# Scan layer of a four-layer kernel: side work placed anew over the 16 steps, own slots for B, and the last column of each state copied by ScalarE

## The edit

1. The last column of each state (`carry`), which must be kept before the state is overwritten by its product with C, is copied by ScalarE behind the next step's decays, and no longer multiplied by ones on GpSimd.
2. B and C rows get tiles of their own. B is loaded five steps ahead and C four; each step issues four DMAs of one row where it issued two of two rows.
3. `spread_loaded` is one semaphore for each block, and each consumer waits for its own block.
4. Softplus is taken in two parts, block 0 and blocks 1 and 2.
5. The side work moves to other steps on every engine. The transposes and first projection of a chunk are done at the end of the chunk two before it; each block product (`to_dx`) stands inside the scan, between its blocks 1 and 2; the spreads go out at i = 9, 10, 11 in place of 11, 12, 13; the output projections stand at i = 8 and 12 in place of 13 and 14; the sums of odd pairs move from even to odd steps.

```diff
@@ sync
             def body(n, first, last):
                 for i in range(N):
-                    if i == 7 and not last:
-                        store_bc(n + 1)
...
                     if i < N - C_SLOTS:
-                        sp.wait_ge(part_ready, n * N + i + 1)
-                        load_bc(n, i + C_SLOTS)
+                        load_c(n, i + C_SLOTS)
                     elif not last:
-                        sp.wait_ge(part_ready, n * N + i + 1)
-                        load_bc(n + 1, i + C_SLOTS - N)
-                    if i in (11, 12, 13) and not last:
-                        spread_out(n + 1, i - 11)
-                    if i == 14 and not first:
+                        load_c(n + 1, i + C_SLOTS - N)
+                    if i < N - C_SLOTS - 1:
+                        load_b(n, i + C_SLOTS + 1)
+                    elif not last:
+                        load_b(n + 1, i + C_SLOTS + 1 - N)
+                    if i == 5 and not last:
+                        store_bc(n + 1)
+                    if i in (9, 10, 11) and not last:
+                        spread_out(n + 1, i - 9)
+                    if i == 13 and not first:
                         store(n - 1)
@@ vector
                 if i == 0:
-                    dve.wait_ge(spread_loaded, (n + 1) * REPS * 16)
+                    for j in range(DVE_J):
+                        dve.wait_ge(spread_loaded[j], (n + 1) * SPREADS)
...
                 for j in range(JB):
                     if j == DVE_J:
+                        if i in (10, 11, 12) and prepare:
+                            to_dx(n + 1, i - 10)
                         dve.wait_ge(inflow_2_ready, u + 1)
...
-                    if i == 11 and not last:
-                        to_dx(n + 1, 0)
-                    if i == 12 and not last:
-                        to_dx(n + 1, 1)
-                        to_dx(n + 1, 2)
+                    if i == 8 and not first:
+                        to_result(n - 1, 0)
                     if i == 13 and not first:
-                        to_result(n - 1, 0)
-                    if i == 14 and not first:
                         to_result(n - 1, 1)
@@ scalar
+            def save_carry(n, i):
+                act.wait_ge(state_ready, (n * N + i + 1) * JB)
+                settle(act)
+                s_.copy(carry[:, 1, i, :], state[:, i % STATES, :, T - 1]).then_inc(carry_saved, 1)
...
             def body(n, first, last):
                 for i in range(N):
+                    if not last:
+                        if i == 0:
+                            to_raw(n + 1, 0)
+                        if i == 2:
+                            to_raw(n + 1, 3)
+                        if i == 4:
+                            to_raw(n + 1, 5)
+                        if i == 6:
+                            to_dbc(n + 1)
+                        if i == 7:
+                            to_v(n + 1, 1)
+                        if i == 8:
+                            to_e(n + 1, BLOCKS_1_2, 2)
+                        if i == 9:
+                            to_back(n + 1, BLOCK_0, 1)
+                    if i == 15 and more:
+                        to_u(n + 2, 1)
                     if i < N - 2:
                         copy_b(n, i + 2)
                     elif not last:
                         copy_b(n + 1, i + 2 - N)
...
+                    if i in (10, 11, 12) and not last:
+                        to_delta(n + 1, i - 10)
                     if i < N - 1:
                         decay_of(n, i + 1)
                     elif not last:
                         decay_of(n + 1, 0)
+                    save_carry(n, i)
+                    if not last:
+                        if i == 0:
+                            to_raw(n + 1, 1)
+                        if i == 1:
+                            to_raw(n + 1, 2)
+                        if i == 3:
+                            to_raw(n + 1, 4)
+                        if i == 4:
+                            silus(n + 1)
+                        if i == 6:
+                            to_v(n + 1, 0)
+                        if i == 7:
+                            to_v(n + 1, 2)
+                            to_e(n + 1, BLOCK_0, 1)
+                        if i == 8:
+                            to_log(n + 1, BLOCK_0, 1)
+                        if i == 9:
+                            to_log(n + 1, BLOCKS_1_2, 2)
+                        if i == 10:
+                            to_back(n + 1, BLOCKS_1_2, 2)
+                    if i == 10 and more:
+                        guess_root(n + 2)
+                    if i == 12 and more:
+                        normalize(n + 2)
+                    if i == 14 and more:
+                        to_u(n + 2, 0)
@@ gpsimd
-                    pool.wait_ge(state_ready, (u + 1) * JB)
-                    g_.tensor_tensor(carry[:, 1, i, :], state[:, i % STATES, :, T - 1], ones[:],
-                                     ALU.mult).then_inc(carry_saved, 1)
                     pool.wait_ge(carry_saved, u + 1)
                     settle(pool)
...
-                    if i == 13 and more:
+                    if i == 10 and more:
                         refine(n + 2)
@@ tensor
             def sum_delta(m, j):
+                pe.wait_ge(terms_ready, m * 2 + min(j, 1) + 1)
...
                 for i in range(N):
+                    if not last:
+                        if i == 0:
+                            project_in(n + 1, 1)
+                            project_in(n + 1, 2)
+                        if i == 1:
+                            project_in(n + 1, 3)
+                    if i == 1 and not first:
+                        accumulate(n - 1, N // 2 - 1)
...
                     if i == 4:
                         skip(n)
-                    if i % 2 == 0 and i >= 4:
-                        accumulate(n, i // 2 - 2)
-                    elif i % 2 == 0 and not first:
-                        accumulate(n - 1, N // 2 - 2 + i // 2)
+                        accumulate(n, 0)
...
+                    if i in (9, 10, 11) and not last:
+                        if i == 9 and not first:
+                            pe.wait_ge(result_ready, n * 2 + 1)
+                        sum_delta(n + 1, i - 9)
+                    if i in (5, 7, 9, 11, 13):
+                        accumulate(n, (i - 3) // 2)
...
+                    if i == 14 and more:
+                        transpose(n + 2, 0)
+                        transpose(n + 2, 1)
+                    if i == 15:
+                        accumulate(n, N // 2 - 2)
+                        if more:
+                            project_in(n + 2, 0)
```

More of the change, by code:

```diff
@@ L792, in mamba_layer @@
     DVE_J = 2
-    REPS = 4 * JB
+    SPREADS = 4 * 16
     SEED = 2
+    BLOCK_0, BLOCKS_1_2 = slice(0, 1), slice(1, JB)
     x_c = x.rearrange("b h w c -> (b h w) c").rearrange("(g p i) c -> g p i c", p=128, i=PER)
@@ L875, in mamba_layer @@
         bc_stored = sem("bc_stored")
-        bc_loaded = [sem(f"bc{s}_loaded") for s in range(C_SLOTS)]
+        b_loaded = [sem(f"b{s}_loaded") for s in range(C_SLOTS)]
+        c_loaded = [sem(f"c{s}_loaded") for s in range(C_SLOTS)]
         v_summed = sem("v_summed")
@@ L884, in mamba_layer @@
         dx_ready = sem("dx_ready")
-        spread_loaded = sem("spread_loaded")
+        spread_loaded = [sem(f"spread{j}_loaded") for j in range(JB)]
         b_copied = sem("b_copied")
@@ L973, in store_bc, with row_of, load_b, load_c @@
                              ).then_inc(bc_stored, 16)
-            def load_bc(m, i):
+            def row_of(m, i, first, q):
+                at = first + i % 2 * N + i // 2 * 2 + q
+                return bc_rows[bass.ds(m % 2, 1)].rearrange("s r t -> (s r) t")[at:at + 1, :].to_broadcast([64, T])
+            def load_b(m, i):
                 for q in range(2):
[L978 to L981, removed]
+                    sp.dma_start(b_all[64 * q:64 * q + 64, i % C_SLOTS, :], row_of(m, i, 0, q)
+                                 ).then_inc(b_loaded[i % C_SLOTS], 16)
+            def load_c(m, i):
+                for q in range(2):
+                    sp.dma_start(c_all[64 * q:64 * q + 64, i % C_SLOTS, :], row_of(m, i, 2 * N, q)
+                                 ).then_inc(c_loaded[i % C_SLOTS], 16)
             def spread_out(m, j):
@@ L997, in _ @@
             for i in range(C_SLOTS):
-                load_bc(0, i)
+                load_b(0, i)
+                load_c(0, i)
             for j in range(JB):
                 spread_out(0, j)
+            sp.wait_ge(b_copied, 1)
+            sp.wait_ge(inflow_2_ready, 1)
+            load_b(0, C_SLOTS)
             def body(n, first, last):
                 for i in range(N):
-                    if i == 7 and not last:
-                        store_bc(n + 1)
-                    if i == N - C_SLOTS and not last:
+                    if i == N - C_SLOTS - 1 and not last:
```

(113 more changed lines are left out.)

42 lines of the change are left out of this document (5 added, 37 removed).

## What the kernel has to compute

```python
def _mamba(u, W_in, conv_w, conv_b, W_x, W_dt, b_dt, A_log, D, W_out):
    xz = jnp.einsum('blc,ec->ble', u, W_in)
    xs, z = jnp.split(xz, 2, axis=-1)
    xp = jnp.pad(xs, ((0, 0), (d_conv - 1, 0), (0, 0)))
    xc = sum((xp[:, k:k + L, :] * conv_w[:, k] for k in range(d_conv))) + conv_b
    xc = jax.nn.silu(xc)
    dbc = jnp.einsum('bld,ed->ble', xc, W_x)
    dt = dbc[..., :dt_rank]
    Bm = dbc[..., dt_rank:dt_rank + d_state]
    Cm = dbc[..., dt_rank + d_state:]
    delta = jax.nn.softplus(jnp.einsum('blr,dr->bld', dt, W_dt) + b_dt)
    A = -jnp.exp(A_log)
    dA = jnp.exp(delta[..., None] * A)
    dBu = delta[..., None] * Bm[:, :, None, :] * xc[..., None]
    def step(h, inp):
        dA_t, dBu_t, C_t = inp
        h = dA_t * h + dBu_t
        y = jnp.einsum('bdn,bn->bd', h, C_t)
        return (h, y)
    ...
    y = jnp.swapaxes(ys, 0, 1) + xc * D
    y = y * jax.nn.silu(z)
    return jnp.einsum('bld,cd->blc', y, W_out)
```

## The kernel as it stood

| | before |
|---|---|
| median of 3 runs | 12874.56 us (12859.74 to 12915.95) |
| the profiled execution | 12913.63 us, span 12911.8 us |
| busy, whole span | PE 71%, DVE 59%, ACT 46%, POOL 44%, PEld 39% |
| scans L1084 (VectorE) | x3072, 1266 ns each |
| product with C L1349 (GpSimd) | x1024, 3437 ns each |
| decays L1225 (ScalarE) | x3072, 680 ns each |
| loads of B and C, L980 | x2048, 256 KB each, 4.1 us to landing |
| spreads, L988 | x768, 256 KB each, 5.0 us to landing |

### Its profile

One profiled execution on the slowest core, in us unless ns is written; L12 is line 12 of the kernel. 1 busy time (PEld: TensorE's weight loads), 2 busy tenths in 40 slices (PEclk: granted clock), 3 DMA queues, 4 the chain that ended last, 5 costly groups with the idle time before them and its releaser, 6 DMA issues. The chain is left out here.

```text
span 12911.8 us, 156608 instructions
## 1 busy us (share of the span) xinstructions
PE 9142.2 (71%) x43276; PEld 5069.1 (39%) x43276; DVE 7588.9 (59%) x11084; ACT 5936.0 (46%) x9766; POOL 5717.4 (44%) x4357
## 2 busy tenths in 40 slices
PE   8999999999965566666666666666666666666555
PEld 6777777777743222222222222222222222222233
DVE  3232223232269566666666666666666666666699
ACT  2323223232345455555555555555555555555455
POOL 0000000000023366666666666666666666666633
PEclk9989899898976677777777777777777777777766
DMA  1011010101112233333333333333333333333322
GB/s 31 15 19 24 15 29 15 29 15 20 19 57 79 75 98 106 96 103 104 97 104 102 99 104 98 103 105 95 105 101 100 106 98 102 105 96 105 93 80 77
DMA packets 726855, 975.93 MB, mean 76 GB/s; under 512 B 263089, under 2 KB 362162, under 8 KB 726802
## 3 DMA queue, kind: packets, MB, share of 16 engines
q1 hardware_dynamic: 726802, 975.35, 28.0%
HBM read 664.74 MB, written 109.05 MB: 60 GB/s over the span
## 5 line engine op out<-in xcount | busy, mean ns | idle before, releaser
L1084 DVE TENSOR_TENSOR_SCAN mamba_state<-mamba_ps,mamba_carry,mamba_inflow 128x512 f32<-128x512 f32 x3072 | 3717.7, 1266 | 1390.7 <-ACT mamba_ps L1225 626.4
L1349 POOL TENSOR_TENSOR mamba_state<-mamba_state,mamba_bc_all 128x1536 f32<-128x1536 f32 x1024 | 3519.9, 3437 | 188.2 <-POOL mamba_carry L1344 188.2
L1225 ACT ACTIVATE mamba_ps<-mamba_spread,mamba_a_neg 128x512 f32 (+1 forms) x3072 | 1953.1, 680 | 513.5 <-DVE mamba_state L1084 512.8
L379 POOL COPY conv_staged<-conv_wide 64x480 f32 x320 | 184.8, 580 | 3386.1 <-PE conv_ps L399 1703.5
L1070 DVE TENSOR_TENSOR mamba_inflow<-mamba_spread,mamba_ps 128x1024 f32<-128x1024 f32 x1024 | 1246.7, 1218 | 652.6 <-DMA mamba_spread<-mamba_raw 540.0
L1438 PE MATMUL mamba_ps<-mamba_state,mamba_fold 128*64 128x512 f32 x6144 | 1569.0, 654 | 50.6 <-POOL mamba_state L1349 50.6
L1328 POOL TENSOR_TENSOR mamba_inflow<-mamba_spread,mamba_bc_all 128x512 f32<-128x512 f32 x1024 | 1298.2, 1268 | 231.2 <-DMA mamba_spread<-mamba_raw 231.2
L1425 PE MATMUL mamba_ps<-mamba_raw,mamba_ident 128*128 128x512 f32 x768 | 581.4, 849 | 1046.5 <-ACT mamba_back L1205 603.3
L1344 POOL TENSOR_TENSOR mamba_carry<-mamba_state,mamba_ones 128x3 f32<-128x3 f32 x1024 | 199.4, 195 | 2321.6 <-DVE mamba_state L1084 2313.7
L420 PE MATMUL conv_ps<-conv_w_sq,conv_square 128*100 128x96 f32 x9600 | 1112.8, 252 | 0.0
L320 ACT ACTIVATE conv_square<-conv_ps 128x500 f32<-128x500 f32 x960 | 563.6, 587 | 1079.4 <-PE conv_ps L408 1079.4
(11 more groups left out here) (131 smaller groups left out, 14199.5 us busy)
## 6 DMA issues: line engine op xcount, KB each, us to landing
mamba_bc_all<-bc_rows SPq DMA_DIRECT2D x2048, 256.0 KB, 4.1
mamba_spread<-mamba_raw SPq DMA_DIRECT2D x768, 256.0 KB, 5.0
mlp_tok<-x SPq DMA_DIRECT2D x256, 192.0 KB, 2.4
conv_normed<-in_x SPq DMA_DIRECT2D x16, 1536.0 KB, 16.7
conv_image<-in_x SPq DMA_DIRECT2D x16, 1536.0 KB, 10.1
x<-conv_image SPq DMA_DIRECT2D x16, 1536.0 KB, 9.4
x<-mlp_tok SPq DMA_DIRECT2D x128, 192.0 KB, 1.9
mamba_tok<-x SPq DMA_DIRECT2D x128, 192.0 KB, 3.3
```

The lines of the kernel that those rows point to most:

```text
L1084: v.tensor_tensor_scan(state[:, i % STATES, j, :], ps[:, DECAY_BANK + j, :], inflow[:, i % 2, j, :], start, ALU.mult, ALU.add).then_inc(st ...
L1225: ins = s_.activation(ps[:, DECAY_BANK + j, :], spread_of(n, i % 2, 0)[:, j, :], ACT.Exp, scale=a_neg[:, j, i // 2:i // 2 + 1])
L1349: g_.tensor_tensor(state[:, i % STATES, :, :], state[:, i % STATES, :, :], bc_all[:, i % C_SLOTS, 1, :].unsqueeze(1).to_broadcast([128, JB ...
```

## Forecast, written ahead of the run

No engine is full; VectorE waits 40 us of each 122.8 us chunk, mostly on the chain preparing the next chunk. Gains of 22.4 us a chunk, 64 times, 1430 us, give about 11440, said as 11400 us, 8 in 10 between 10950 and 11900.

## On the chip

The edit saved 9.9% of the run time.

The changed kernel takes 11620.96 us (median of 4 runs, 11616.0 to 11625.16), the kernel before beside it 12895.26 us. The ratio is 0.9014, 95% interval 0.8988 to 0.9040: 1274 us less. The first rows are the page of the changed kernel, the engines and then the 40 slices of the span.

What follows compares the result with a forecast made beforehand.

Steps and rivals of the forecast that it cites:

- Spreads: VectorE's wait before its inflows for the spread blocks, 8.4 us a chunk, counted as gone with spreads about two steps sooner.
- Sums of the chunk before: VectorE's wait before its scans for the sums of the chunk before, 4.0 us a chunk, counted as gone.
- The term that was mis-sized: VectorE's waits around the deltas and the decays, about 25 us a chunk, of which 10 were counted as gone.
- What was said to stay: Second and third delta still follow through TensorE and ScalarE; activation pair with table loads stays whole between decays; no size.
- The column copied by ScalarE: GpSimd loses 0.2 us a step of copying plus a gap; not the limit, so little gain; ScalarE gains as much work.
- the doubled issues of B and C: B and C loads become twice as many DMA issues, priced at nothing.
- The rival of the prediction: GpSimd's product waits for ScalarE's copy; with denser ScalarE order, 0.5 us on 1024 steps, about 13390 us; slower 0.04.

## Afterwards

### Why the prediction was right

It forecast 11400 us, 10950 to 11900, and a gain with a chance of 0.94. The kernel took 11621 us, against 12895 before (ratio 0.9014, interval 0.8988 to 0.9040). The sum was 22.4 us a chunk; one chunk read in each trace lost 20.5 us (122.8 to 102.3), and VectorE's waits, taken over some 30 chunks, fell by 19.7 (39.0 to 19.3). Where a part is said below to be worth so many us, it was put back alone into the changed kernel, and the worth is the difference of the two ratios to the kernel before, times 12895 us.

**The main cause.** Half of the gain comes from where the three deltas of the next chunk and their block products stand among the 16 steps. With them alone put back to their old places the changed kernel took 12276 us (ratio 0.9498 and not 0.9014), worth 624 of the 1274 us. ScalarE's timeline of the kernel before shows the old order:

```profile
8066.14 0.58 ACT L1209 COPY mamba_raw<-mamba_ps 128x512 f32<-128x512 f32 x1 [5.25 <-PE mamba_ps L1425]
...
8079.30 0.58 ACT L1209 COPY mamba_raw<-mamba_ps 128x512 f32<-128x512 f32 x1 [10.27 <-PE mamba_ps L1425]
```

ScalarE had to copy two deltas ahead of one group of decays, with a block product on VectorE and a sum of four terms on TensorE between the copies (5.25 us of standing), and the third sum waited for a block product that stood behind the scan which those decays feed (10.27 us). In the changed order one delta falls to each step, and each block product stands inside the scan, so TensorE can sum the next delta while VectorE scans. Around the products VectorE waits 4.4 us in a chunk of the changed kernel, and 15.0 with the deltas put back. The new steps and the place inside the scan were put back together, so their shares stay open.

**Spreads: right.** The prediction counted 8.4 us a chunk for the wait at a chunk's start as gone, and it is gone. Moving the spreads alone back in the DMA queue cost 307 us (4.8 us a chunk), with waits of 6.7 us: the second block's spread left 16.1 us and the third's 17.8 us after their data were ready. The issues stand in one queue in program order, behind loads that wait for GpSimd.

**Sums of the chunk before: right.** 4.0 us a chunk was counted as gone; 0.6 us is left, before the gating. With the transposes and input projections alone put back to their old steps, 4.5 us a chunk returned and the time rose 175 us.

**The term that was mis-sized.** Of the waits around deltas and decays, about 25 us a chunk, 10 were counted as gone. The waits before scans for decays, and before block products, themselves fell from 24.9 to 7.4 us, but 9.6 us came up in new places: VectorE's inflows now wait 9.3 us a chunk, 8.0 of them for ScalarE's copy of B (at most 1.7 before), and the output projections are waited for (2.0 us, none before). Net 7.9 us gone. Much of ScalarE's side work stood between its copy of B and its decays, and now stands ahead of the copy, so its lateness shows up there and no longer only before the scan. A run fits this: with the transposes and input projections put back, so that ScalarE's copies for the projections stand behind the copy of B again, the wait for it was 3.5 us a chunk. The mechanism was right and the size off: 2.1 us too much in each of 64 chunks is 134 us, and the 0.6 us left of the sums 38 us more, close to the 160 us by which the summed gain (1434 us) was above the measured one (1274). The other 61 of the 221 us over the forecast are the rounding of the forecast (41) and the base, 12895 us and not 12875 (20).

That the sum came so close is in part luck: the new waits had no term in it, and neither had the earlier loads of B, which worked the other way (below).

**What was said to stay did stay.** ScalarE's timeline of the changed kernel:

```profile
8035.29 1.28 ACT L1197 ACT_TABLE_LOAD   x1 [1.38 <-PE mamba_ps L1467]
8036.58 1.48 ACT L1197 ACTIVATE mamba_xc<-mamba_raw 128x1536 f32<-128x1536 f32 x1
8037.97 1.47 ACT L1198 ACTIVATE mamba_gate<-mamba_raw 128x1536 f32 x1
8039.46 1.28 ACT L1200 ACT_TABLE_LOAD   x1
8040.75 0.59 ACT L1236 COPY mamba_ps<-mamba_b_all 128x512 f32<-128x512 f32 x1
```

From 8035.29 to 8040.75 it is taken up with the two activations and two table loads, and VectorE waits 3.55 us for the copy behind them and 0.78 us for the decays. The 1.38 us of idleness ahead of them is a wait for TensorE's products with D: one chunk later it is 1.98 us, and in the kernel before, where those products are done in time, there is next to none (0.6 us ahead of 33 loads). The Trainium skill, on the page "ScalarE: Activation LUTs", section "What ACT_TABLE_LOAD costs", puts a load at about 1283 ns, which these rows confirm. It adds a drain of 1380 ns to every switch, which they don't show: the activation starts 1.29 us after the first load, and the second load starts as the activation ahead of it ends. The second delta is the other wait that stayed, 4.2 us. Its sum starts at 8075.36, as soon as ScalarE has made the last piece of softplus for blocks 1 and 2:

```profile
8074.25 1.05 ACT L1226 ACTIVATE mamba_back<-mamba_back 128x1024 f32<-128x1024 f32 x1
```

That piece stands behind the decays of its step, so the second delta follows it through TensorE and ScalarE with nothing to hide it.

**The column copied by ScalarE: right that it gives little.** With the copy back on GpSimd alone the kernel took 11594 us, ratio 0.8979 (0.8959 to 0.9000), not slower than the changed kernel. GpSimd still waits for VectorE's scans there, 547 us in 3000, and is not the limit.

**What the prediction left out.** It priced the doubled issues of B and C at nothing, and gave the earlier load that the own tiles for B allow no term. Loading B five steps ahead and not four is worth 200 us of the gain: with four, ScalarE's copies wait 9.3 us a chunk for their loads, in the changed kernel 0.03 us (0.9/29.0). The wait was in the trace of before, 259.3 us in 32.6 chunks (8.0 each), on an engine that was busy only about half of the time; it counted because VectorE's inflow and ScalarE's own decays stand behind that copy. What the doubled issues themselves cost was not tried.

The rival of the prediction, a copy behind the decays that delays GpSimd and costs 0.5 us a step, didn't occur. What each part gives was measured by putting it back into the changed kernel. Deltas and spreads together are worth 836 us, the transposes and projections 175 and the earlier B 200; with the column's copy, at -45, that is 1166 us of the 1274, but no part was tried alone on the kernel before, so this sum doesn't show that nothing else matters. Not tried apart: the softplus in two pieces, the output projections' new steps, one semaphore for each block of the spreads, the earlier store of B and C, and the sums of pairs, of which all but the first now stand a step earlier (not only the odd ones).

### What to carry to other kernels

Where engines run their lists in order, look for a round trip (TensorE, ScalarE, VectorE) of which two turns stand between two steps of the main loop: one turn a step, begun inside the step, was worth 10 us a chunk here (624/64). In a DMA queue that waits in program order, a transfer whose data are ready stands behind every wait ahead of it; compare the time of its data with the time of its issue. An engine that is busy half of the time can still be the one to relieve, if the main loop waits for what stands last in its list, and what is moved off one wait is in part found again at the next one in the same list.

### What was not expected of the hardware

TensorE's granted clock rose with the denser work: 0.78 over the stage before (TensorE busy 62%), 0.84 after (72%). Inside one chunk it still falls in a gap. TensorE had stood 5.76 us when the sum of the second delta began (its timeline first, then the granted clock by stretch, the last column but two):

```profile
8075.36 2.07 PE L1461 MATMUL mamba_ps<-mamba_raw,mamba_ident 128*128 128x512 f32 x2 [5.76 <-ACT mamba_back L1226]
8077.22 1.71 PE L1461 MATMUL mamba_ps<-mamba_logs,mamba_ident 128*128 128x512 f32 x2
8078.77 1.02 PE L1461 MATMUL mamba_ps<-mamba_raw,mamba_ident 128*128 128x512 f32 x2
```

```profile
8069.00:8072.00 3.00, 0.59 (x4) 0.00 (x0) 2.81 (x3) 3.00 (x5) 3.00 (x1) 0.96 0.00 0
8072.00:8075.00 3.00, 0.00 (x0) 0.00 (x0) 2.87 (x4) 2.23 (x5) 2.11 (x4) 0.50 0.23 82
8075.00:8078.00 3.00, 2.64 (x3) 1.17 (x4) 2.14 (x2) 1.10 (x4) 3.00 (x2) 0.50 0.73 191
8079.00:8086.00 7.00, 5.51 (x14) 2.02 (x14) 4.57 (x5) 3.34 (x7) 3.02 (x8) 1.00 0.86 222
```

At 0.50, its level of 1.2 GHz, the first pair took 2.07 us, and the second, during which the clock rose, 1.71; at 1.00, its level of 2.4 GHz, a pair took 1.02. The second delta, the one that VectorE still waits 4.2 us for, comes out of this slow stretch. An estimate from these rows is that it is 1.7 us later for it (1.05 and 0.69 us over 1.02).
